# Loading the feed-forward weight slice one step ahead in the output stage of a fused attention and ternary feed-forward layer

### Which function is being tuned?

```python
# x: (2, 8192, 2048) f32; 16 heads of 128
xn = layernorm(x)
def attn(x, wq, wk, wv, wo):
    q, k, v = [(x @ w.T).reshape(b, s, 16, 128) for w in (wq, wk, wv)]
    q, k = apply_rope(q), apply_rope(k)
    # attention runs over the 16 heads of one token
    weights = softmax(einsum('bshd,bstd->bsht', q, k) / sqrt(128))
    return einsum('bsht,bstd->bshd', weights, v).reshape(b, s, 2048) @ wo.T
def ffn(x, weight):
    w_scale = max(mean(abs(weight)), 1e-6)
    w_quant = clip(round(weight / w_scale), -1, 1)
    a_scale = clip(max(abs(x), axis=-1), 1e-8)
    x_quant = clip(round(x * (127 / a_scale)), -127, 127)
    return (x_quant @ w_quant.T) * (w_scale * a_scale / 127)
return x + attn(xn, wq, wk, wv, wo) + ffn(xn, weight)
```

### What does the change do?

The wf slice of step 0 is loaded ahead of the loop, and that of step n+1 is issued in step n, behind step n's wo slice and ahead of its stores. The order in which slices take the three buffers stays as it was. The wf matmuls use two PSUM banks in turn (by m) where they used three.

```diff
-        fbanks = [pj[0], ps, pav[1]]
+        fbanks = [pj[0], ps]
         obanks = [pj[1], pav[0]]
-        for n in range(4):
+
+        def emit_wf_load(n):
             parf = wcb_state["i"] % 3
             waits = list(w_done["wf"])
             if wcb_free[parf] is not None:
                 waits.append(wcb_free[parf])
             ev_wf = P.emit("sync", lambda e, n=n, parf=parf: e.dma_start(
-                out=wcb[parf][:], in_=wT[wfid, n].rearrange("i c o -> i (c o)")),
+                out=wcb[parf][:],
+                in_=wT[wfid, n].rearrange("i c o -> i (c o)")),
                 waits=waits, inc=sWcb[parf], inck=16)
             wcb_state["i"] += 1
+            return parf, ev_wf
+
+        pre = emit_wf_load(0)
+        for n in range(4):
+            parf, ev_wf = pre
             paro = wcb_state["i"] % 3
             waits = list(w_done["wo"])
             if wcb_free[paro] is not None:
                 waits.append(wcb_free[paro])
             ev_wo = P.emit("sync", lambda e, n=n, paro=paro: e.dma_start(
-                out=wcb[paro][:], in_=wT[woid, n].rearrange("i c o -> i (c o)")),
+                out=wcb[paro][:],
+                in_=wT[woid, n].rearrange("i c o -> i (c o)")),
                 waits=waits, inc=sWcb[paro], inck=16)
             wcb_state["i"] += 1
+            if n < 3:
+                pre = emit_wf_load(n + 1)
             ev_f = ev_o = None
             ev_xrs = []
             for m in range(NSUB):
@@ -618,7 +628,7 @@
-                fbank = fbanks[(n * NSUB + m) % 3]
+                fbank = fbanks[m % 2]
                 obank = obanks[m % 2]
```

### What does the profiler show before the change?

One profiled execution on the slowest core, in us unless ns is written; L12 is line 12 of the kernel. 1 busy time (PEld: TensorE's weight loads), 2 busy tenths in 40 slices (PEclk: granted clock), 3 DMA queues, 4 the chain that ended last, 5 costly groups with the idle time before them and its releaser, 6 DMA issues.

```text
span 3047.2 us, 19734 instructions; the slowest of 8 cores (3017.1 to 3047.2 us)
## 1 busy us (share of the span) xinstructions
PE 1280.8 (42%) x6148; PEld 611.6 (20%) x6148; DVE 674.1 (22%) x1060; ACT 210.8 (7%) x305; POOL 153.0 (5%) x216
## 2 busy tenths in 40 slices
PE   0000000016060150021765991574984387597477
PEld 0000000002020020020322441332432233243333
DVE  5100002201302213351110226311234411002411
ACT  1000000000000000021000112200111300001300
POOL 0000001100000000120000001100000100000100
PEclk9999999998585585555887995687997588798588
DMA  3899998666767668365444434144552234532042
GB/s 99 100 112 113 112 111 154 165 172 162 157 200 168 196 173 178 97 145 146 140 156 149 167 119 124 35 159 132 196 169 65 74 115 154 172 142 107 15 166 97
DMA packets 328899, 412.51 MB, mean 135 GB/s; under 512 B 243424, under 2 KB 284512, under 8 KB 315232
## 3 DMA queue, kind: packets, MB, share of 16 engines
q1 hardware_dynamic: 299296, 285.42, 31.0%
q0 software_dynamic: 17984, 92.28, 20.3%
q10 hardware_dynamic: 11520, 33.56, 3.6%
HBM read 310.54 MB, written 125.83 MB: 143 GB/s over the span
## 4 chain that ended last, share of the span: by engine, by line
PE 33%; DMA 33%; SPq 12%; DVE 11%; issue 4%; another core or an unknown queue 2%; ACT 2%; POOL 1%; DVEq 1%; ACTq 0%; POOLq 0%
DMA wstage<-wbf 13%; PE pj L438 9%; SPq L283 8%; DMA wT<-wstage 7%; DMA wcb<-wT 6%; PE ps L438 4%; SPq L393 4%; PE pj L646 4%; PE pav L646 4%; PE pav L438 4%; PE pj L631 3%; DMA wf<-wf 3%; DMA wbf<-wq 3%; PE ps L631 3%; PE pav L631 3%
## 5 line engine op out<-in xcount | busy, mean ns | idle before, releaser
L438 PE MATMUL pj<-xnT,wcb 128*128 128x512 bf16 x1536 | 355.7, 392 | 471.1 <-DMA wcb<-wT 452.6
L438 PEld LDWEIGHTS pj<-xnT,wcb 128*128 128x128 bf16 x1536 | 153.4, 100 | 666.8 <-issue 497.4
L222 PE MATMUL pav<-onescol,wsacc 128*1 128x1 f32 x2 | 0.2, 164 | 581.7 <-DVE wsacc L216 581.7
L438 PE MATMUL ps<-xnT,wcb 128*128 128x512 bf16 x768 | 173.6, 379 | 0.0
L438 PE MATMUL pav<-xnT,wcb 128*128 128x512 bf16 x768 | 173.6, 379 | 0.0
L631 PE MATMUL pj<-wcb,xqT 128*128 128x512 bf16 x384 | 102.8, 428 | 100.7 <-DMA wcb<-wT 100.7
L212 DVE TENSOR_REDUCE wstmp<-AVs 128x1 f32<-128x1024 bf16 x32 | 39.0, 1220 | 443.6 <-DMA AVs<-wbf 442.4
L512 PE MATMUL pav<-AVs 128*128 128x128 bf16 x256 | 37.4, 300 | 214.2 <-DVE AVs L498 162.4
L538 PE MATMUL ps<-KT,QT 128*128 128x128 bf16 x128 | 18.8, 296 | 250.4 <-ACT Abuf L548 245.2
L222 PEld LDWEIGHTS pav<-onescol,wsacc 128*1 128x1 f32 x2 | 0.1, 80 | 581.6 <-issue 581.6
L646 PE MATMUL pj<-wcb,attnT 128*128 128x512 bf16 x512 | 115.7, 379 | 0.5 <-issue 0.4
(11 more groups left out here) (95 smaller groups left out, 1205.9 us busy)
## 6 DMA issues: line engine op xcount, KB each, us to landing
wcb<-wT SPq DMA_DIRECT2D x80, 2048.0 KB, 9.4
wT<-wstage SPq DMA_DIRECT2D x80, 512.0 KB, 3.0
x_sub<-x ACTq DMA_DIRECT2D x16, 1024.0 KB, 5.0
wf<-wf POOLq DMA_DIRECT2D x32, 512.0 KB, 6.8
xr<-x ACTq DMA_DIRECT2D x64, 256.0 KB, 3.9
out<-xr SPq DMA_DIRECT2D x64, 256.0 KB, 2.2
xstage<-x_sub POOLq DMA_DIRECT2D x16, 512.0 KB, 4.2
xstage<-q POOLq DMA_DIRECT2D x16, 512.0 KB, 5.5
```

Of the source, the lines that this page charges most:

```text
L438: xnT=xnT: e.matmul(bank[:], wcb[par][:, c * 512 + j * 128:c * 512 + (j + 1) * 128], xnT[:, c * TT:(c + 1) * TT], start=(c == 0), stop=(c ...
```

### How fast was the old version?

| | before |
|---|---|
| median of 3 runs | 3053.23 us |
| lowest to highest | 3049.08 to 3066.37 us |
| profiled execution, own time | 3048.83 us |
| its span (slowest core) | 3047.2 us |
| spans of the cores | 3017.1 to 3047.2 us |
| TensorE busy | 1280.8 us (42%) |
| VectorE busy | 674.1 us (22%) |
| TensorE idle ended by a wf slice's landing (L631, three rows together) | 194.7 us |

### Faster or slower?

The edit saved 1.6% of the run time.

| | before | after |
|---|---|---|
| median | 3061.76 us (10 runs) | 3009.07 us (10 runs) |
| ratio to before, 95% interval | | 0.9837 [0.9815, 0.9858] |
| profiled execution: span of the slowest core | 3047.2 us | 3013.1 us |
| four output stages, sum on a core (median of the 8 cores) | 611.4 us | 568.9 us |
| TensorE's waits for slices at the 12 borders, sum on a core (median of 8) | 131.3 us | 89.9 us |

The kernel became faster by 1.6%. The ratio leaves out runs in which the cores of one die ran longer at a lower clock, so it is not quite the quotient of the medians. The lower rows of the table are added up from the timelines of all eight cores: a stage lasts from its first to its last matmul; a "border" is the passage from one column slice n to the next, three in each of four token tiles.

A forecast was written before the change was run, and what follows sets the result against it. TensorE was taken to set the pace of the output stage while it has weights, and to stand still at each step border. Gains of 8 x 3.5 + 4 x 4.9 = 48 us, less about 3 us, gave 3008 us, 8 in 10 between 2982 and 3032.

The forecast's parts named there:

- The main cause: At each output-stage step border, the wf group of 16 matmuls starts at once, gaining 3.5 us at full clock.
- the wait that is left: At output-stage borders, wo matmuls start about 10.4 us after the border, leaving TensorE waiting near 7 us.
- The rival in which the two queued slices share the engines: Output stage: wo still lands at 14.1 us, each step about 1.5 us longer, 3072 us; no separate chance given.
- The slow first group: After a border's wait the clock still falls; the slow first group (5.9 us) only moves from wf to wo.
- the last step of a tile: In each token tile's last output-stage step, wo comes alone, some 1.4 us sooner.
- the opening loads of the first tile: In tile 0 the output stage's opening loads share with a third slice, costing about 3 us.

### Why was the prediction right?

The forecast was 3008 us and the median is 3009.07 us. The cause that was forecast is the one that the runs show. That the two numbers agree to 1 us is luck: the forecast started from 3053 us, the median of three runs, while ten runs gave 3062 us, so that 45 us of gain were forecast and about 50 us measured. Two small terms of the sum were wrong, in opposite directions.

- **The main cause: one wf group of 16 matmuls per border now runs while the wo slice is on its way.** Between two column slices TensorE waited 11.0 us for a slice (mean of 96 borders on eight cores), since both loads were issued on SyncE behind the last store. Now it waits 7.6 us, for wo alone. The difference, 3.4 us, is the length of one wf group at full clock (3.45 us from one group's start to the next). Twelve borders make 12 x 3.4 = 41 us, and the four output stages became 42.5 us shorter (611.4 to 568.9 us, median of eight cores). With every load left in its new place, but the first wf group of a step made to wait for wo as well, the waits went back to 10.8 us (mean), the output stages to 610.3 us and the time to 0.997 of the kernel before: the overlap is what gains. With the bank change alone the time was 0.998 of before, with 1 inside the interval.

- **What sets the wait that is left was read rightly.** The forecast said that wo would land about 10.4 us behind the border, as wf did before, for it is issued behind the same last store and is now the first of its pair. Measured, the first wo group starts 11.1 us behind the border (3.45 us of wf matmuls and 7.6 us of wait), where wf groups started after 11.0 us; the 10.4 us came from a single border. The rival in which the two queued slices share the engines, so that wo still takes 14.1 us, did not happen: the first in the queue kept the short time (9.2 us for wf before, 9.5 us for wo after, from issue to landing, median of the slowest core) and the second the long one (14.1 and 15.1 us). With the wo load issued ahead of the last store, after the wf matmuls that free its buffer, the wait fell further, to 3.2 us per border, and the kernel to 0.964 of before.

- **The slow first group only moved, as forecast.** At the borders read (about 2515 us in the trace of the kernel before, 2500 us in that of the changed one) the granted clock is down to 0.50 (1.2 GHz) before the wait ends. The first group after a wait took 5.7 us on average before (wf) and 5.6 us after (wo), from its start to that of the next group, against 3.45 us at full clock, so what the clock costs hardly changed.

- **Wrong: the last step of a tile.** There wo is loaded with nothing behind it, and the forecast gave this border 1.4 us more. The mean wait there is 7.6 us, the same as at the two borders where a wf slice follows in the queue (7.6 us). The lone wo loads landed 9.1 us after their issue and those with a follower after 9.2 us (means over eight cores). The step that failed took the quickest landings of the kernel before (7.7 to 7.8 us) for those of a lone load within the output stage. They belong to two lone loads issued ahead of the last output stage, while the attention phase ran; the loads that opened the two output stages before it had a follower and landed in 7.9 and 8.1 us. A slice queued behind did not delay the one ahead, so its absence won nothing; the term was 4 x 1.4 = 5.6 us, and measured about 0. The Trainium skill, in "DMA: Bandwidth & Descriptors", section "Queues, rings and completion order", states that each DMA engine consumes the descriptors of a ring in their order, though a later one may finish its write first. By that rule the follower starts behind the slice ahead and does not hold it up, and the waits of 7.6 us with and without a follower agree.

- **Wrong: the opening loads of the first tile.** Three slices are queued there now instead of two, and the forecast charged 3 us. From the first issue to the first matmul it took 9.0 us before and 9.2 us after (mean of eight cores): here too the slice that is waited for is the first in the queue, and the third came in behind it.

- **The sum.** Corrected it reads 12 x 3.4 = 41 us, beside 45 us forecast (48 less 3). The ratio 0.9837 is about 50 us (43 to 57 by its interval), and the eight cores' stages show 42.5 us of it. In the two profiled executions the first output stage also began 3.7 us earlier (median), and the phases between the output stages took 963.9 us against 966.3, neither of which the change explains; among kernels with the same prologue and the same phases that start lay anywhere from 1439 to 1451 us, and those phases took 964 to 968 us. Whether such scatter makes up all of the rest stays open.

### What carries over to other kernels?

Look at what stands ahead of a load in the program order of its issuing engine: here weight loads whose buffers were free stood behind stores that waited for the last results of the step. Count what bringing one of two loads ahead is worth by the work that can run before the other lands, which was one group of 16 matmuls here and not the whole wait. Then look at the load that is left: issuing it as soon as its buffer is free, ahead of the last store, took the time from 0.9837 to 0.9637 of before (3009 to 2954 us), somewhat more than the first step had brought.

### What did the runs show of the hardware?

A 2 MB load queued behind another on SyncE's queue cost the one ahead nothing that could be seen: it landed 9.2 us after its issue with a follower and 9.1 us without, and the waits were 7.6 us in both cases. A wait of a few microseconds may or may not cost TensorE its clock. With the wo load issued ahead of the last store, 50 of 96 first groups ran at full clock, after waits of 1.5 to 4.1 us, and 46 were slow (4.4 to 6.4 us instead of 3.45), after waits of 2.2 to 5.8 us. The two ranges overlap, so the length of the wait alone did not decide it. After waits of 7.6 or 11 us, with the change and before it, the first group took 5.6 to 5.7 us on average. A later landing can therefore cost more than its own length: of the 65.6 us that issuing the wo load earlier saved in the output stages, 14 us came from faster first groups.
